# Hidden units of the last tile behind the attention, and their ReLU, square and split at the next step's begin

**Profile.** One profiled execution on the slowest core, in us unless ns is written; L12 is line 12 of the kernel. 1 busy time (PEld: TensorE's weight loads), 2 busy tenths in 40 slices (PEclk: granted clock), 3 DMA queues, 4 the chain that ended last, 5 costly groups with the idle time before them and its releaser, 6 DMA issues.

```text
span 112.1 us, 3003 instructions
## 1 busy us (share of the span) xinstructions
PE 107.1 (96%) x827; PEld 102.6 (91%) x827; DVE 93.3 (83%) x311; ACT 80.5 (72%) x336; POOL 66.1 (59%) x106
## 2 busy tenths in 40 slices
PE   6998999999999899999999999999999999999980
PEld 6997999899998799999999999999999999999840
DVE  1029888559798899999999999999999999988861
ACT  4007925996939779796979788697969798898330
POOL 2005825865462765787587567757875875269624
PEclk9999999999999999999999999999999999999999
DMA  3999999970000020014004000500130040005034
GB/s 91 309 304 335 423 408 402 414 313 19 6 0 0 0 94 3 6 40 147 0 0 160 27 0 0 187 0 0 54 133 0 0 173 14 3 0 187 0 140 140
DMA packets 6535, 12.70 MB, mean 113 GB/s; under 512 B 640, under 2 KB 3200, under 8 KB 6400
## 3 DMA queue, kind: packets, MB, share of 16 engines
q1 hardware_dynamic: 6240, 12.36, 30.3%
q10 hardware_dynamic: 288, 0.26, 0.7%
HBM read 8.42 MB, written 2.10 MB: 94 GB/s over the span
## 4 chain that ended last, share of the span: by engine, by line
PE 78%; POOL 6%; DVE 5%; issue 4%; ACT 4%; POOLq 1%; ACTq 0%; DVEq 0%
PE s_ps L425 7%; PE s_ps L426 7%; PE s_ps L427 7%; PE o_ps L425 6%; PE o_ps L426 6%; PE o_ps L427 6%; PE g_ps L486 6%; PE f_ps L503 4%; PE f_ps L557 4%; PE o_ps L496 3%; POOL rstd L859 3%; PE s_ps L394 3%; PE s_ps L419 2%; PE g_ps L439 2%; DVE pt_lo L943 1%
## 5 line engine op out<-in xcount | busy, mean ns | idle before, releaser
L680 ACT ACTIVATE probs<-s_ps,neg_max,rstd 128x77 f32<-128x77 f32 x112 | 42.8, 439 | 7.7 <-DVE neg_max L918 7.7
L808 POOL TENSOR_TENSOR probs<-probs,recip 128x308 f32<-128x308 f32 x27 | 19.1, 708 | 21.3 <-DVE recip L924 21.2
L425 PE MATMUL o_ps<-u_hi,pt_hi 128*128 128x256 f32 (+1 forms) x80 | 23.8, 297 | 0.0
L680 ACT ACTIVATION_READ_ACCUMULATOR probs<-s_ps,neg_max,rstd 128x1 f32 x112 | 22.5, 201 | 0.0
L427 PE MATMUL o_ps<-u_lo,pt_hi 128*128 128x256 f32 (+1 forms) x80 | 22.4, 280 | 0.0
L426 PE MATMUL o_ps<-u_hi,pt_lo 128*128 128x256 f32 (+1 forms) x80 | 22.4, 280 | 0.0
L425 PE MATMUL s_ps<-a_hi,xt_hi 128*128 128x308 f32 x64 | 22.0, 344 | 0.0
L426 PE MATMUL s_ps<-a_hi,xt_lo 128*128 128x308 f32 x64 | 19.4, 304 | 0.0
L427 PE MATMUL s_ps<-a_lo,xt_hi 128*128 128x308 f32 x64 | 19.4, 303 | 0.0
L426 PEld LDWEIGHTS o_ps<-u_hi,pt_lo 128*128 128x128 f32 (+1 forms) x80 | 15.1, 189 | 0.0
L425 PEld LDWEIGHTS o_ps<-u_hi,pt_hi 128*128 128x128 f32 (+1 forms) x80 | 15.1, 188 | 0.1
(11 more groups left out here) (172 smaller groups left out, 253.8 us busy)
## 6 DMA issues: line engine op xcount, KB each, us to landing
xt_sb<-in_xt_p SPq DMA_DIRECT2D x4, 512.0 KB, 11.8
x_sb<-in_x_p SPq DMA_DIRECT2D x4, 512.0 KB, 12.5
x_sb<-x_tr SPq DMA_DIRECT2D x7, 256.0 KB, 2.3
out<-y_sb SPq DMA_DIRECT2D x6, 256.0 KB, 2.3
wqt_sb<-in_wq_p SPq DMA_DIRECT2D x4, 256.0 KB, 5.2
wo_sb<-in_wo_p SPq DMA_DIRECT2D x1, 1024.0 KB, 10.9
wk_sb<-in_wk_p SPq DMA_DIRECT2D x3, 256.0 KB, 3.4
wv_sb<-in_wv_p SPq DMA_DIRECT2D x1, 512.0 KB, 8.9
```

Source lines behind the costliest of these rows:

```text
L425: pe.matmul(out_ap, hi, rhs_hi, start=first, stop=False)
L680: e = act.activation(probs_of(t)[:, par, h * TK:(h + 1) * TK], s_ps[:, 2 * par + half, (h - half * H // 2) * TK:(h - half * H // 2 + 1) * TK],
L808: pool.tensor_tensor(rows, rows, recip[:, par, hs].unsqueeze(2).broadcast_to([P, H // 2, TK]), ALU.mult).then_inc(probs_ready, 1)
```

**Timings so far.**

| what | value |
|---|---|
| median of 3 runs | 114.49 us (114.0 to 116.25) |
| the profiled execution's own time | 113.92 us |
| its span in the profile | 112.1 us |
| PE busy | 107.1 us (96%) |
| PEld busy | 102.6 us (91%) |
| DVE busy | 93.3 us (83%) |
| ACT busy | 80.5 us (72%) |
| POOL busy | 66.1 us (59%) |
| chain that ended last, by engine | PE 78%; POOL 6%; DVE 5%; issue 4%; ACT 4% |

**Reference program.**

```python
q, k, v = (xn @ Wq) * SCALE, (context @ Wk) * SCALE, context @ Wv      # xn = layernorm(x)
attn = softmax(einsum('bqhc,bkhc->bhqk', q, k))
x1 = x + einsum('bhqk,bkhc->bqhc', attn, v).reshape(B, Tq, h * C) @ Wo + bo
shared = square(relu(x1n @ Ws1)) @ Ws2                                 # x1n = layernorm(x1)
prob = trunc(softmax of the top 2 of x1n @ Wr)                         # 0, unless one of them is 1
out = x1 + shared + sum over e of prob[e] * (square(relu(x1n @ W1[e])) @ W2[e])
```

**Patch.** The hidden units of tile t - 1 move on TensorE from ahead of the attention of t to behind it. ScalarE does their ReLU at the begin of the next step, ahead of the copy of the turned probabilities, and behind it a new Square that writes the high part `h2_hi`, which was a copy on VectorE. VectorE makes the square as the product of the units in PSUM and their ReLU, and the low part, at the begin of that step as well. The result of t - 2 moves ahead of the sum of t (`attended`), and some waits follow.

```diff
--- before.py
+++ after.py
@@ -508,15 +508,10 @@
                 pe.wait_ge(h2lo_ready, t + 1)
                 three(to, h2_hi[:, par, :], h2_lo[:, par, :], ws2_hi[:, :], ws2_lo[:, :], True, True).then_inc(rows_ready, 1)
 
-            def ffn(t, par):
-
-                pe.wait_ge(g_ready, t)
-                if not isinstance(t, int) or t >= 2:
-                    pe.wait_ge(relu_done, t - 1)
+            def units(t):
+
                 if live(t - 2, TILES):
-                    if not isinstance(t, int) or t >= 3:
-                        pe.wait_ge(y_ready, t - 2)
-                    ffn_rows(t - 2, par, f_ps[:, 0:D])
+                    pe.wait_ge(y_ready, t - 1)
                 hidden(t - 1, g_sb)
 
             def attention(t, par):
@@ -548,8 +543,13 @@
                     scores(t + 2, par, ((0, 0),))
                     transposes_x1(t, par)
                     scores(t + 2, par, ((0, 1), (1, 0), (1, 1)))
-                ffn(t, par)
+                if live(t - 2, TILES):
+                    if not isinstance(t, int) or t >= 3:
+                        pe.wait_ge(y_ready, t - 2)
+                    ffn_rows(t - 2, par, f_ps[:, 0:D])
+                pe.wait_ge(g_ready, t)
                 attention(t, par)
+                units(t)
 
 
             pe.wait_ge(fill_ready, 1)
@@ -601,7 +601,7 @@
             ffn_rows(LAST - 2, 0, late_row_banks[LAST - 2])
             attention(LAST, 0)
             transposes(LAST + 1, 1)
-            pe.wait_ge(relu_done, LAST - 1)
+            pe.wait_ge(h2_ready, LAST - 1)
             hidden(LAST - 1, g_sb)
             pe.wait_ge(wrsq_ready, 1)
             for c in range(DCH):
@@ -611,7 +611,7 @@
             attention(LAST + 1, 1)
             pe.wait_ge(g_ready, LAST + 1)
             pe.wait_ge(y_ready, LAST - 2)
-            pe.wait_ge(relu_done, LAST)
+            pe.wait_ge(h2_ready, LAST)
             hidden(LAST, g_last)
             transposes_x1(TILES, 0)
             late_rows(LAST - 1)
@@ -687,13 +687,18 @@
                 act.wait_ge(hidden_ready, t + 1)
                 act.activation(h_relu[:, par, :], hidden_units(t), ACT.Relu).then_inc(relu_done, 1)
 
+            def hi_of_squares(t, par):
+                wait_apart(act, relu_done, t + 1)
+                act.activation(h2_hi[:, par, :], h_relu[:, par, :], ACT.Square).then_inc(h2hi_ready, 1)
+
             def step(t, par):
+                if live(t - 2, TILES):
+                    relu(t - 2, par)
+                    hi_of_squares(t - 2, par)
                 copy_transposes(t, par)
                 copy_x1(t, g_sb)
                 exps(t + 1, 1 - par, 1)
-                relu(t - 1, 1 - par)
-                if live(t + 2, TILES):
-                    exps(t + 2, par, 0)
+                exps(t + 2, par, 0)
 
             def hi_of_u(b, i):
                 act.wait_ge(u_ready[b], i + 1)
@@ -743,6 +748,8 @@
                 act.wait_ge(rvar2_done, t + 1)
                 act.activation(y_part[:, t % 2, :], late_row_banks[t], ACT.Identity, scale=rvar2[:, t:t + 1]).then_inc(part_ready, 1)
 
+            relu(LAST - 2, 0)
+            hi_of_squares(LAST - 2, 0)
             copy_pairs(LAST, 0)
             exps(LAST + 1, 1, 1)
             act.wait_ge(ptlo_last, last_count(LAST))
@@ -958,14 +965,11 @@
 
             def squares(t, par):
                 dve.wait_ge(relu_done, t + 1)
-                dve.tensor_tensor(h2_of(t, par), h_relu[:, par, :], h_relu[:, par, :], ALU.mult).then_inc(h2_ready, 1)
-
-            def hi_of_squares(t, par):
+                dve.tensor_tensor(h2_of(t, par), hidden_units(t), h_relu[:, par, :], ALU.mult).then_inc(h2_ready, 1)
+
+            def lo_of_squares(t, par):
                 wait_apart(dve, h2_ready, t + 1)
-                dve.tensor_copy(h2_hi[:, par, :], h2[:, par, :]).then_inc(h2hi_ready, 1)
-
-            def lo_of_squares(t, par):
-                wait_apart(dve, h2hi_ready, t + 1)
+                dve.wait_ge(h2hi_ready, t + 1)
                 dve.tensor_tensor(h2_lo[:, par, :], h2[:, par, :], h2_hi[:, par, :].bitcast(F32),
                                   ALU.subtract).then_inc(h2lo_ready, 1)
 
@@ -984,6 +988,9 @@
                                          in1=x1_rows, op0=ALU.mult, op1=ALU.add).then_inc(y_late if late(t) else y_ready, 1)
 
             def step(t, par, ahead=None):
+                if live(t - 2, TILES):
+                    squares(t - 2, par)
+                    lo_of_squares(t - 2, par)
                 lo_of_transposes(t, par)
                 stats_x1(t - 1, 1 - par)
                 if ahead:
@@ -1004,14 +1011,11 @@
                 if ahead:
                     variance_x(t + ahead, par)
                 rvar_x1(t - 1, 1 - par)
-                squares(t - 1, 1 - par)
-                hi_of_squares(t - 1, 1 - par)
+                if live(t - 2, TILES):
+                    result(t - 2, par)
                 attended(t, par)
-                lo_of_squares(t - 1, 1 - par)
                 if last_one:
                     return
-                if live(t - 2, TILES):
-                    result(t - 2, par)
                 reciprocals(t + 2, par, 0)
 
             def all_stats_x(t, par):
@@ -1102,6 +1106,8 @@
                 hs = slice(first, first + 2)
                 dve.reciprocal(recip[:, 1, hs], sums_of(1, 1, first - H // 2, 2, True)).then_inc(recip_ready, 1)
 
+            squares(LAST - 2, 0)
+            lo_of_squares(LAST - 2, 0)
             lo_of_pair(LAST, 0, 0)
             reciprocals(LAST + 1, 1, 0)
             lo_of_pair(LAST, 0, 1)
@@ -1109,7 +1115,6 @@
             dve.tensor_copy(pt_hi[:, PB:PB + P], last_turned(LAST)).then_inc(pthi_last, 1)
             lo_of_last(LAST)
             part_reciprocals(H // 2, exp_part, 1)
-            result(LAST - 3, 1)
             part_reciprocals(H - 2, exp_done, 2 * TILES)
             dve.wait_ge(recip_ready, 2 * TILES + 1)
             rows = probs[:, 1, HALF + 2 * TK:HK].rearrange("p (h k) -> p h k", k=TK)
```

**Effect.** Change in run time: +7.0%.

The changed kernel takes 122.03 us (median, 121.78 to 123.47) against 114.43 us of the kernel before beside it: a ratio of 1.0703, 95% interval 1.0659 to 1.0746. Ratios are taken from fast runs alone (the run of the kernel before at 116.25 us was a slow one), so they are not quotients of the two medians. The profiled execution took 122.03 us, with a span of 119.9 us against 112.1.

The account below looks back on a forecast made before the run. The ring Exps, pt_hi, pt_lo, maxima, Exps, lengthened by ReLU and Square to about 5.7 us, sets the pace instead of TensorE. 13 x 0.5 = 6.5 us, about 1.1 absorbed, leaves +5.4 on 114.5; forecast 119.7 us, range 116.2 to 121.8.

Parts of the forecast that it names:

- TensorE has no gap in the loop: In the loop, the chain of waits passes through TensorE's matmuls alone; one step takes 5.14 us.
- a second loop: Exps of half 0, pt_hi, pt_lo, statistics, maxima, neg_max, Exps: a ring of 5.18 us, idle only at hand-overs.
- ReLU and Square stand in that loop: On ScalarE between Exps and pt_hi, the pair costs an estimated 0.45 to 0.56 us; the ring becomes about 5.7 us.
- 13 x 0.5 = 6.5: Steps 2 to 13 and the tail each pay the pair's cost, 6.5 us in all.
- About 1.1 us is absorbed first: TensorE's reserve: pt_lo ends at 76.00, attention starts at 77.08, so about 1.1 us of the loss is absorbed.
- the sum: The pair's 6.5 us less the absorbed 1.1 us leaves +5.4 us on 114.5.
- The square and split on VectorE fit beside pt_hi: VectorE's squares and split fit beside ScalarE's copy pt_hi; what VectorE saves, the cast, lies outside the ring.
- A gain of a few tenths from x1 never being late: Rival: the ring has slack, TensorE keeps 5.14 us a step, 114.0 us; within 2%: 0.14, faster by over 2%: 0.06.

**Why the prediction saw the direction and missed the size.**

The forecast was +5.2 us, to 119.7 with a range up to 121.8; measured were +7.6, to 122.03. The main cause of the loss: after the Exps of half 0, the way back to the low part of the turned probabilities (pt_lo on VectorE), from which the next maxima and the next Exps follow, was made longer on three engines at once. Each of the three is enough for a step of about 5.7 us in place of 5.12: with a ReLU and a Square of scratch data put into the kernel before and nothing else of the change, it took 120.89 us.

| what of the change is in place | time, us | ratio to before | step, us |
|---|---|---|---|
| all | 122.03 | 1.0703 | 5.72 |
| ScalarE's ReLU and Square (scratch data, in the kernel before) | 120.89 | 1.057 | 5.66 |
| TensorE's units behind attention and result | 120.21 | 1.0539 | 5.68 |
| VectorE's square and split behind the reciprocals that wait for the Exps | 119.85 | 1.0555 | 5.69 |
| none of these three | 115.94 | 1.0142 | 5.29 |

The last three rows are kernels that leave ScalarE's ReLU and Square out of the steps, so they tell causes apart and are no repair.

Point by point:

- *TensorE has no gap in the loop, and a second loop, Exps, pt_hi, pt_lo, maxima, Exps, is as tight, 5.18 us.* Right. In the changed kernel both engines that had been full got idle time, and the step grew to 5.72 us: a loop of waits sets it.
- *ReLU and Square stand in that loop and cost 0.45 to 0.56 us a step; 13 x 0.5 = 6.5.* Right in mechanism and, for the pair alone, in size: the scratch pair in the kernel before cost 0.53 us a step, 6.88 us. The whole change cost 0.58 us a step, 7.55 us, and 0.25 us ahead of the first; no run divides that rest further. From the start of the ReLU to pt_hi it is 0.59 us in the changed kernel: the Square waits for the ReLU and starts 0.10 us behind its end (79.23, 79.33), while pt_hi, which waits for neither, starts 0.10 us ahead of the Square's end (79.54, 79.64).
- *About 1.1 us is absorbed first, since pt_lo is early for TensorE's attention.* This step failed. In the loop the reserve is there, 0.83 us by the timeline (attention 76.83, end of pt_lo 76.00; the 1.1 took the start of the attention, 77.08, from the chain of waits), and with the scratch pair alone it shrinks to 0.30 (80.61, 80.31). But it is not there at the end. First two lines of the tail of the kernel before, then one with the scratch pair alone:

```profile
99.93 0.42 DVE L929 TENSOR_TENSOR pt_lo<-g_ps,pt_hi 128x256 fp32r<-128x256 f32 x1
...
100.41 0.38 PE L425 MATMUL o_ps<-u_hi,pt_hi 128*128 128x256 f32 x1
```

```profile
107.25 0.39 PE L428 MATMUL o_ps<-u_hi,pt_hi 128*128 128x256 f32 x1 [0.69 <-DVE pt_lo L940]
```

  In this tail, without scores between, the attention of tile 14 starts 0.06 us behind the end of its pt_lo (99.93 + 0.42 = 100.35). With the pair TensorE waits 0.69 us for that pt_lo, starts again 0.06 us behind its end, and the span grew by 6.8 us, all but 0.1 us of the 6.88. In the changed kernel TensorE waits there 0.73 us for the split of the squares, makes the rows from it, starts the attention at 108.30, and the span grew by 7.8, as much as pt_hi came later (7.80). In the end nothing was absorbed. Of the 7.8 - 5.4 = 2.4 us that the sum was short, this term is 1.1, the 13 steps are 7.55 - 6.5 = 1.05, and 0.25 lie ahead of them. (The terms as written, 114.5 + 6.5 - 1.1, give 119.9 us, not 119.7.)
- *The square and split on VectorE fit beside pt_hi, and only ScalarE's pair matters.* In the changed kernel they fit: the split (h_lo, the low part of the squares) ends at 80.11, pt_hi at 80.23. But the units behind the result, and the square and the split behind the reciprocals, are two more rings that hold the step at 5.68 and 5.69 us once the pair is out, which the prediction did not see. It was right by one sufficient cause and would have misled a repair: with ReLU and Square left out of the steps the kernel still took 121.31 us, with the units back ahead of the attention 121.79, with both 119.85. The third ring holds the step with a split of 0.53 to 0.65 us; in the changed kernel, where the split takes 0.29 to 0.41, the chain of waits from 72 to 87 us does not go that way.
- *A gain of a few tenths from x1 never being late.* The wait for it is gone, and worth nothing in a step that TensorE no longer bounds.

The three costs do not add, since the longest ring alone counts: 6.1 to 6.6 us each by the runs with one of them, 7.6 us together. The 1.4% (1.7 us) that remain with none of the three are put down by the trace to VectorE's wait for GpSimd's rstd (1/deviation of later rows) ahead of the square, in every second step; no run took that wait away, so this is not shown.

The change took the cast from a VectorE that was busy 9.98 of 10.23 us. The Trainium skill (Perfetto Trace Analysis, Optimizing Scalar/DVE Operations) says that moving work to ScalarE may make sense if VectorE is saturated. VectorE did get free, 9.08 of 11.45 us, but ScalarE's idle time of before stood ahead of the Exps, and the work was put behind them, where there was none; the kernel went from 114.43 to 122.03 us.

**What to carry to other kernels.**

Where engines run their lists in order and wait for each other once a step, follow the chain from an instruction to the same instruction one step later, through every engine that the change touches, and add it up; a busy share tells nothing of such a ring. When one cause is found, look for the next ring before a repair is forecast: taking out one of several sufficient causes returns almost nothing, and only the run with all of them out shows that the list is complete. Put a wait for a late engine (here a 0.18 us reciprocal) behind work that is ready, not ahead of it, and look at what that wait releases on a third engine. Look at the tail for whether a reserve in the loop is still there.

**What the runs showed of the hardware.**

The square on VectorE, 128x128 in fp32, took 0.57 us and more in the loop of the kernel before, with both operands in SBUF and GpSimd at work on the probabilities and the residual; the same square took 0.29 us in its tail with GpSimd idle (106.55). With one operand in PSUM it took 0.29 us in the changed kernel although GpSimd's product ran beside it (79.26, both). The split, two operands in SBUF, took 0.29 us in every step of the kernel with none of the three ways long, where GpSimd did nothing beside it, and 0.65 us where GpSimd's product ran beside it (with ReLU and Square left out and the units ahead of the attention: 78.76, beside GpSimd's 78.56 to 79.26). The Trainium skill (SBUF — State Buffer, Who interferes with whom) says that a VectorE instruction with two SBUF inputs contends with a GpSimd instruction that reads SBUF; these rows agree.
